# Layer norms: two of seven chunks of the subtraction and of the multiplication on GpSimd

## What was changed

Of the subtractions VectorE keeps chunks 0 to 4, and GpSimd does 5 and 6. Of the multiplications GpSimd does chunks 3 and 6, into the buffer of the squares (sq), which is free by then; VectorE does the others into xn. ScalarE and TensorE take the chunks in the old order and wait on a semaphore of the engine that made each. The hardware loops over subtractions, squares, multiplications, transposes and copies are unrolled, and four semaphores are added.

```diff
--- before.py
+++ after.py
@@ -156,7 +156,10 @@
 
     nc = env.nc
     with Stage(env, name) as st:
-        s = st.sems("centered squared variance root normed transposed copied chain variance2 root2")
+        s = st.sems("meaned centered centered_pool squared variance root normed transposed copied chain variance2 root2 inverted normed_pool")
+        SUB_POOL = (NCH - 2, NCH - 1)
+        MUL_POOL = (3, NCH - 1)
+        OWN = [i for i in range(NCH) if i not in MUL_POOL]
         G2 = 2 * CG
         T = 2 * NG
         xc = st.sb("xc", [P, T, C])
@@ -171,19 +174,13 @@
         psT = [st.ps(f"psT{k}", [P, 1024]) for k in range(2)]
         block = st.open_block()
 
-        def chunks(engine, chunk):
-
-            chunk(0, 0, True)
-            with engine.Fori(0, NCH // 2) as m:
-                for k in range(2):
-                    chunk(m * 2 + k + 1, 1 - k, False)
-
         @block.vector
         def _(dve):
             ch = Count(dve, s["chain"])
             ch.done(nc.vector.tensor_reduce(mean[:, :], env.X[:, :, :], AX.X, ALU.add))
             ch.done(nc.vector.tensor_scalar(mean[:, :], mean[:, :], 1.0 / C, None, ALU.mult))
-            with dve.Fori(0, NCH) as i:
+            nc.vector.nop().then_inc(s["meaned"], 1)
+            for i in range(SUB_POOL[0]):
                 g = bass.ts(i, G2)
                 nc.vector.tensor_tensor(xc[:, g, :], env.X[:, g, :], bc(mean[:, g], [P, G2, C]), ALU.subtract).then_inc(s["centered"], 1)
             ch.total, ch.base, ch.n = ch.n, ch.n, 0
@@ -210,18 +207,33 @@
                 ch.done(nc.vector.reciprocal(var2[:, :], std2_all[:, :]))
                 ch.done(nc.vector.tensor_tensor(rstd[:, :], rstd[:, :], var2[:, :], ALU.mult))
 
-            def chunk(i, k, first):
-                if not first:
-
-                    dve.wait_ge(s["transposed"], ONE + i - 1)
+            nc.vector.nop().then_inc(s["inverted"], 1)
+            for n, i in enumerate(OWN):
+                if n > 1:
+
+                    dve.wait_ge(s["transposed"], ONE + OWN[n - 2] + 1)
                 g = bass.ts(i, G2)
-                nc.vector.tensor_tensor(xn[k][:, :, :], xc[:, g, :], bc(rstd[:, g], [P, G2, C]), ALU.mult).then_inc(s["normed"], 1)
-            chunks(dve, chunk)
+                nc.vector.tensor_tensor(xn[n % 2][:, :, :], xc[:, g, :], bc(rstd[:, g], [P, G2, C]), ALU.mult).then_inc(s["normed"], 1)
+
+        @block.gpsimd
+        def _(pool):
+            pool.wait_ge(s["meaned"], ONE + 1)
+            for i in SUB_POOL:
+                g = bass.ts(i, G2)
+                nc.gpsimd.tensor_tensor(xc[:, g, :], env.X[:, g, :], bc(mean[:, g], [P, G2, C]), ALU.subtract).then_inc(s["centered_pool"], 1)
+            pool.wait_ge(s["centered_pool"], ONE + 2)
+            pool.wait_ge(s["inverted"], ONE + 1)
+            for i in MUL_POOL:
+                g = bass.ts(i, G2)
+                nc.gpsimd.tensor_tensor(sq[:, g, :], xc[:, g, :], bc(rstd[:, g], [P, G2, C]), ALU.mult).then_inc(s["normed_pool"], 1)
 
         @block.scalar
         def _(act):
-            with act.Fori(0, NCH) as i:
-                act.wait_ge(s["centered"], ONE + i + 1)
+            for i in range(NCH):
+                if i in SUB_POOL:
+                    act.wait_ge(s["centered_pool"], ONE + SUB_POOL.index(i) + 1)
+                else:
+                    act.wait_ge(s["centered"], ONE + i + 1)
                 g = bass.ts(i, G2)
                 nc.scalar.activation(sq[:, g, :], xc[:, g, :], ACT.Square).then_inc(s["squared"], 1)
             act.wait_ge(s["variance"], ONE + 1)
@@ -230,8 +242,8 @@
                 act.wait_ge(s["variance2"], ONE + 1)
                 nc.scalar.activation(std2_all[:, :], var2[:, :], ACT.Sqrt).then_inc(s["root2"], 1)
 
-            def chunk(i, k, first):
-
+            for i in range(NCH):
+                k = i % 2
                 act.wait_ge(s["transposed"], ONE + i + 1)
                 if steps:
 
@@ -240,24 +252,27 @@
                                          psT[k][:, 0:CCOL].rearrange("p (n l) -> p l n", l=steps), ACT.Copy).then_inc(s["copied"], 1)
                 else:
                     nc.scalar.activation(xT[:, bass.ts(i, CCOL)], psT[k][:, 0:CCOL], ACT.Copy).then_inc(s["copied"], 1)
-            chunks(act, chunk)
 
         @block.tensor
         def _(pe):
             pe.wait_ge(s["centered"], ONE + 5)
             keep_busy(nc, env, psT[1][:, 512:1024], 11)
 
-            def chunk(i, k, first):
-
-                pe.wait_ge(s["normed"], ONE + i + 1)
-                if not first:
+            for i in range(NCH):
+                k = i % 2
+                if i in MUL_POOL:
+                    pe.wait_ge(s["normed_pool"], ONE + MUL_POOL.index(i) + 1)
+                    src = sq[:, bass.ts(i, G2), :]
+                else:
+                    pe.wait_ge(s["normed"], ONE + OWN.index(i) + 1)
+                    src = xn[OWN.index(i) % 2]
+                if i > 1:
 
                     pe.wait_ge(s["copied"], ONE + i - 1)
                 for g in range(CG):
-                    last = nc.tensor.transpose(psT[k][:, g * P:(g + 1) * P], xn[k][:, 2 * g:2 * g + 2, :].rearrange("p a c -> p (a c)"),
+                    last = nc.tensor.transpose(psT[k][:, g * P:(g + 1) * P], src[:, 2 * g:2 * g + 2, :].rearrange("p a c -> p (a c)"),
                                                env.ident[:, :])
                 last.then_inc(s["transposed"], 1)
-            chunks(pe, chunk)
 
 
 def norm_rows_stage(env, name, eps, xT, rows, blank, sorted_rows, renorm=False, std2_all=None):
```

## The program it belongs to

```python
def _ln_c(v, eps=1e-06):
    m = jnp.mean(v, axis=-1, keepdims=True)
    s = jnp.var(v, axis=-1, keepdims=True)
    return (v - m) / jnp.sqrt(s + eps)
...
    x = x + _L0_conv_ref(_ln_c(x), ...)
    t = _to_tokens(x)
    t = t + _L0_ffn_ref(_ln_t(t), ...)      # _ln_t: the same with eps 1e-05
    x = _from_tokens(t, x)
...
```

## The kernel as it stood

| | before |
|---|---|
| median of 3 runs | 3942.08 us |
| profiled execution | 3936.23 us, span 3934.2 us |
| PE busy | 2851.4 us (72%) |
| DVE busy | 2337.9 us (59%) |
| ACT busy | 1322.8 us (34%) |
| POOL busy | 575.0 us (15%) |

### Profiler output for the unedited kernel

How to read it: one execution, slowest core, us unless ns; L and a number is a source line. 1 busy time by engine, 2 the same in 40 slices (tenths; PEclk the granted TensorE clock), 3 DMA queues, 4 the chain that set the end, 5 groups by cost and what they waited for, 6 DMA issues and landing times. The chain is left out here.

```text
span 3934.2 us, 52460 instructions
## 1 busy us (share of the span) xinstructions
PE 2851.4 (72%) x17099; PEld 1469.9 (37%) x17100; DVE 2337.9 (59%) x2782; ACT 1322.8 (34%) x1835; POOL 575.0 (15%) x767
## 2 busy tenths in 40 slices
PE   4399999999947654001999993788857486598997
PEld 3145445454536523000333331566632344222222
DVE  4799888888644645300666665677763705355554
ACT  2211111111024321000555552455633201477775
POOL 0000000000000003875455552100000100000000
PEclk8699999999979975555999996899978797799998
DMA  4600000000020019201000002000000000100001
GB/s 75 138 3 5 2 5 2 5 5 3 5 38 0 0 37 62 69 26 41 25 28 27 28 28 75 12 0 0 0 9 0 14 0 0 28 0 0 0 0 33
DMA packets 157655, 81.63 MB, mean 21 GB/s; under 512 B 126242, under 2 KB 147284, under 8 KB 156436
## 3 DMA queue, kind: packets, MB, share of 16 engines
q1 hardware_dynamic: 144148, 66.79, 9.1%
q0 software_dynamic: 13440, 13.99, 1.1%
HBM read 45.90 MB, written 34.84 MB: 21 GB/s over the span
## 5 line engine op out<-in xcount | busy, mean ns | idle before, releaser
L919 PE MATMUL na_psO<-xT,ident 128*128 128x448 f32 x1470 | 606.6, 569 | 59.4 <-DVE xT L726 59.3
L1934 DVE SCALAR_TENSOR_TENSOR gated_hid<-gated_psL,gated_undo,gated_sl 128x512 f32<-128x512 f32 x280 | 209.9, 749 | 411.6 <-ACT gated_sl L1892 405.9
L919 PEld LDWEIGHTS na_psO<-xT,ident 128*128 128x128 f32 x1470 | 291.3, 200 | 352.5 <-issue 264.7
L2961 DVE TENSOR_TENSOR gelu_hid<-gelu_gate,gelu_act 128x896 f32<-128x896 f32 x224 | 244.1, 1092 | 223.8 <-PE gelu_psY L2871 121.4
L722 DVE TENSOR_TENSOR xT<-na_sc,na_v 128x2800 f32<-128x2800 f32 x105 | 322.5, 3071 | 39.3 <-PE na_psO L919 35.1
L2929 ACT ACTIVATE gelu_act<-gelu_psU,gelu_b,gelu_undo 128x896 f32<-128x896 f32 x224 | 245.2, 1098 | 104.5 <-PE gelu_psU L2888 104.4
L1892 ACT ACTIVATE gated_sl<-gated_psU,gated_undo 128x512 f32<-128x512 f32 x280 | 192.4, 687 | 237.9 <-PE gated_psL L1816 237.9
L1766 POOL DMA_INDIRECT gated_y_rows<-gated_yr,gated_to x224 | 216.4, 966 | 214.6 <-DVE gated_yr L1924 161.6
L844 ACT ACTIVATE na_sc<-na_psS 128x392 f32<-128x392 f32 x105 | 52.1, 498 | 575.8 <-PE na_psS L907 575.8
L1816 PE MATMUL gated_psU<-gated_xs,gated_w 128*128 128x512 f16 x672 | 203.4, 385 | 34.1 <-DVE gated_hid L1934 33.4
L1564 POOL DMA_INDIRECT gated_sorted_x<-gated_in_rows,gated_in_seat x196 | 209.7, 1070 | 112.6 <-issue 112.6
(11 more groups left out here) (523 smaller groups left out, 4818.1 us busy)
## 6 DMA issues: line engine op xcount, KB each, us to landing
gated_sorted_x<-gated_in_blank SPq DMA_DIRECT2D x1, 7392.0 KB, 23.6
gated_xr<-gated_sorted_x SPq DMA_DIRECT2D x56, 132.0 KB, 2.1
gated_out_y<-gated_y_rows SPq DMA_DIRECT2D x14, 448.0 KB, 6.1
gated_y_rows<-gated_yr,gated_to POOLq DMA_INDIRECT x224, 2.1
na_rows_o<-na_turned SPq DMA_DIRECT2D x60, 56.0 KB
na_rows_v<-na_qkv_rows SPq DMA_DIRECT2D x14, 224.0 KB, 3.1
xT<-na_rows_v SPq DMA_DIRECT2D x8, 392.0 KB, 16.8
gated_sorted_x<-gated_in_rows,gated_in_seat POOLq DMA_INDIRECT x196, 2.2
```

Source lines behind the costliest of these rows:

```text
L919: last = nc.tensor.matmul(psO[parity][:, 0:HD * W], env.ident[:, :], ring[b][:, l].rearrange("p c j -> p (c j)"), start=(kr == 0 and l == ...
L1934: nc.vector.scalar_tensor_tensor(hid[k][j][:, :], psL[j % 2][:, :], undo3[:, :], sl[j % 2][:, :], ALU.mult, ALU.mult).then_inc(s["prod"], 1)
L2961: nc.vector.tensor_tensor(hid[k % 2][:, :, :], gate[(t * NE + e) % 2][:, :, :], act_out[k % 2][:, :, :], ALU.mult).then_inc(s["prod"], 1)
```

## Timing with the edit

About level: a run takes 0.32% more time than it did.

The changed kernel takes 3952.9 us (median of 8 runs, 3943.84 to 3956.12), the one before 3940.76 us in the 8 runs timed with it (3936.08 to 3942.55): ratio 1.0032, 95% interval 1.0022 to 1.0042, 12 us slower. The profiled execution has a span of 3946.8 us (before 3934.2) at a granted clock of 0.86 (before 0.861). PE's busy time is the same (2849.0 us), DVE's rose from 2337.9 to 2344.0 us although two chunks in seven left it, and POOL's from 575.0 to 637.9 us.

The account below looks back on a forecast made before the run. TensorE's fillers, started after VectorE's fifth subtraction, were to bound the norms, the last held by multiplies instead. Five norms +16.5 us, last +3.3, first -2 gave +17.8 us: 3960 us, range 3948 to 3973.

Parts of the forecast that it names:

- What bounds the five like norms: In lstm_norm, sign_norm, win_norm, sample_norm and dyn_norm: TensorE's 22 filler matmuls, 12.6 us, end last; about +3.3 us per norm.
- Size of a collision: Two-input operations run side by side: VectorE's multiply goes from 1083 to 2783 ns, GpSimd's from 1882 to 2741.
- The order of the first multiplies: In the norms, VectorE's first two multiplies take 2.78 us each, the second too late for TensorE.
- A term worked out too large: In the norms, the second multiply comes 1.6 us too late for TensorE.
- Unrolling: First norm: ScalarE's table reloads, 1.28 us each, go and fillers become the bound; an estimated -2 us.
- The sum: Five like norms +16.5 us, last norm +3.3, first norm -2: +17.8 us, 3960 us.
- The strongest case for the other side: Only the f16 operation slows: five norms gain 0.55 us each, renormed one 2.5, first 5.5; 3931 us; chance of faster 0.05.

## Afterwards

### Why the prediction was right in direction and too high in size

The kernel was forecast at 3960 us, 18 us slower than before; it took 3952.9 us, 12.1 us slower than the kernel before in the same runs (3940.76 us; ratio 1.0032, 1.0022 to 1.0042).

The main cause is the one forecast. Where VectorE and GpSimd both have an operation with two inputs in SBUF to run, one waits until the other's has ended. VectorE's five subtractions took 8.12 us, against 7.10 us for all seven before. That delayed two things: VectorE's multiplies began 0.9 us later, and TensorE's filler matmuls, which start at the fifth subtraction, 2.8 us later, with the transposes behind them 2.7 us later on average. In the multiplications VectorE then waited for GpSimd twice more, so its third came late, and TensorE stood 0.4 to 1.5 us for it. The two paths run almost level in the changed kernel, and in four of the five like norms it is the multiplies' that ends last. What shows the cause: with all chunks back on VectorE and the rest of the change kept, the seven norms took 232.6 us in place of 253.5 (the whole kernel 3933.81 us); and with GpSimd's two subtractions only moved behind VectorE's five, beside one-input reductions, they took 232.5 us (the whole kernel 3931.37 us), while GpSimd did the same work.

Point by point:

- **What bounds the five like norms: right for the kernel before, half right for the changed one.** The forecast said that VectorE's time behind the fifth chunk gains nothing because TensorE's fillers end last, and it passed their whole delay on to the end. Delaying only the fillers by 3.0 us, with nothing on GpSimd, made the norms 13.9 us longer in sum, of the 16.3 that GpSimd's subtractions alone cost. But in the changed kernel the end follows VectorE's multiplies: with the fillers started 2.9 us earlier and nothing else changed, the two like norms that kept the clock lasted 35.86 us, the same as without that edit. The third chunk came 6.1 us after the first multiply in both. It did so too with GpSimd's subtractions moved behind VectorE's; there both came 3.0 us earlier, and the norms lasted 32.84 us. With only the multiplications on GpSimd a like norm that kept the clock lasted 34.84 us, 2.1 more than with all on VectorE (32.7); the subtractions added 1.0 to that, by which they delay the multiplies.
- **Size of a collision: too high.** It was read from an f16 operation of another norm: 2.78 us for a VectorE multiply, 2.74 us for GpSimd. Here GpSimd's f32 operation takes 1.69 us by itself and VectorE's 2.6 us when it waits for one. Five subtractions were forecast at 8.6 us and took 8.1, the fillers' delay at 3.5 us and was 2.8.
- **The order of the first multiplies: missed.** Both were forecast at 2.78 us, the second too late for TensorE. VectorE got the first turn: 1.08 + 2.5 = 3.6 us for two, ready before TensorE asked for the second. It was the third multiply that met GpSimd's second and came late.
- **A term worked out too large.** The forecast had the second chunk 1.6 us too late for TensorE. Its own numbers give 0.6: multiplies that start 1.5 us later, at 3116.9, and take 2.78 us each end at 3122.5, and TensorE, with the transposes begun 3.5 us later at 3121.0 and 0.85 us in the first chunk, wants the second at 3121.9. With 0.6 in the five like norms the sum would have been about 13 us, near the 12.1 measured; that would have been partly luck, since the collision was sized too high and most of the gain of unrolling left out.
- **Unrolling: half missed.** The forecast saw that the first norm's repeated table loads would go, and gave the norm -2 us; it was -3.1 us, and the unrolling alone is worth 5.7 us there. It took the pace of the other norms from two chunks that leave VectorE; the unrolling itself gives about 1.0 us in each of the five like norms (32.72 us against 33.74). Most of that, 0.7 us, is the faster pace of multiplies, transposes and copies without loops, 2.17 us for two chunks in place of 2.38.
- **The sum.** Forecast +3.3 us in each of six norms and -2 in the first, 17.8 us. Measured +2.1 in each of five (10.6 in sum), +1.9 in the last, -3.1 in the first: +9.4. In the five, the transposes began 2.7 us later in place of 3.5, TensorE stood 0.8 us on average for the late multiply in place of 1.6, and the rest ran 1.4 us shorter in place of 1.7. The other 3.2 us between the two profiled spans lie outside the norms, where the forecast had nothing.
- **The strongest case for the other side**, that the slowdown belongs to the f16 operation alone, is refuted: beside GpSimd's f32 subtraction VectorE's took 2.63 us, by itself 1.08.

What stays open is the time outside the norms. Over eight kernels that are alike there, one profile each gave 3690 to 3706 us. The window-attention layer alone took 429.8 us before, 432.2 us with the change and 438.8 us in the kernel with the later subtractions, whose granted clock in the 54 us that begin 27 us into the layer was 0.72, against 0.82 with the change and 0.89 before. Whether a norm's timing sets when the clock rises there, or whether it scatters by itself (the kernel before ranged from 3930.61 to 3942.97 us over 25 runs), wasn't separated. It may also be why total times follow the norms only roughly: all on VectorE the norms are 11.4 us shorter than before, but the median only 4.4 us (3933.81 against 3938.2 us; ratio 0.9992, 0.9982 to 1.0001), and with only the multiplications on GpSimd the norms are 6.2 us longer, but the median 17 us (ratio 1.004).

### What to carry to other kernels

Before work goes from VectorE to GpSimd, ask what VectorE runs at that moment: beside its own two-input operations the help costs more than it saves (here 1.5 us for each 1.0 us taken off), beside one-input reductions it cost VectorE nothing here (1.08 us a reduction, 1.07 before). Then ask what the first engine's progress releases; here the fifth subtraction started a 12 us block of TensorE that set the end as long as VectorE did the multiplies, so of a delay of 3.0 us there 2.5 reached the end of a like norm, and a saving behind it would have been worth nothing. Such a bound can change hands with the edit: once GpSimd multiplied too, VectorE's third multiply ended last. When a change also unrolls loops, measure the unrolling by itself: here it hid more than half of a 20.9 us loss.

### What was not expected of the hardware

- The two engines went in turn when both had two-input work: GpSimd 1.69, VectorE 2.63, GpSimd 2.54 us, then VectorE again about 2.6 us and from then on 1.08 us. Which one begins first decides who waits: in the subtractions GpSimd had its bare 1.69 us, in the multiplications VectorE its bare 1.08 us.
- GpSimd's f32 operation with two inputs on 128x896 takes 1.69 us alone, 1.56 times VectorE's 1.08 us.
- With the fillers started earlier in the changed kernel, TensorE stood idle 0.45 us and then 1.51 us between chunks of one norm, and its granted clock went from 1.00 to 0.5; in another norm it stood 1.51 us twice and kept 1.00. Of the five like norms two lasted 35.9 us and three 37.5 to 37.8 us. What decides between them stays open.
